# The slicing stage of a graph transformer: a bias folded into the weights, three copies moved between engines, and a second accumulator

## The chip, the cores and the metric

The kernel runs on one core of one Trainium2 chip. The metric is the time of one execution on the device in microseconds, as the median of several runs. Engines are called TensorE (PE in the profile, PEld its weight loads), VectorE (DVE), ScalarE (ACT), GpSimd (POOL) and SyncE (SP, which here only issues transfers). They run their own instruction streams in order and wait for each other on semaphores.

## The reference

Two layers of graph network and feed-forward follow each other on 8 graphs of 1024 nodes with 128 features. The change touches only the beginning of the last feed-forward, which assigns each node softly to 64 slices in each of 8 heads. Its input is a layer norm without gain or bias over the 128 features:

```python
m = jnp.mean(x, axis=-1, keepdims=True)
v = jnp.var(x, axis=-1, keepdims=True)
x = (x - m) / jnp.sqrt(v + 1e-5)
fx = (x @ W_fx.T + b_fx).reshape(B, N, H, P).transpose(0, 2, 1, 3)
xm = (x @ W_x.T + b_x).reshape(B, N, H, P).transpose(0, 2, 1, 3)
temp = jnp.maximum(temperature, 1e-06)
sw = jax.nn.softmax((xm @ W_slice.T + b_slice) / temp, axis=-1)
snorm = sw.sum(2)
st = jnp.einsum('bhnc,bhng->bhgc', fx, sw) / (snorm + 1e-05)[..., None]
```

The rest of the feed-forward works on `st` (8 x 64 slices, 512 channels), and `sw` is used again at the very end to spread the result over the nodes.

## The kernel before

The program is a row of stages with a barrier behind each: a front stage, an attention stage, the slicing stage (from line 1446 on), a stage on the slice tokens and an output stage. The change lies in `slicing_stage` alone. All numbers are fp32.

**What is prepared.** W_x and W_slice act one behind the other without anything between, so they are multiplied once into a matrix `Wc` of 128 x 512 (8 heads x 64 slices), scaled by 1/temperature. A second set of eight matmuls makes the 512 biases, `bias`, the same on each partition. SP first issues seven loads of weights (`w_loaded`), then X of each graph (512 KB) into one buffer that lies in the memory of ST.

**The loop.** Graph i has eight tiles of 128 nodes; n = 8i + t counts the tiles. Each engine runs its own order, written out by hand:

- VectorE `norm_x` (statistics of a whole graph, eight `bn_stats` and six small operations), GpSimd `power` (variance to -1/2, L132), VectorE `make_shift`, ScalarE `apply` (eight operations, L1665: `xn` = X * rstd + shift; a 129th column of `xn` is always one).
- TensorE `xn_transposes` (eight, L94, into the PSUM tile TP), ScalarE `copy_xnT`.
- For each tile: TensorE `logits` (L1576, into one of two PSUM tiles LG), VectorE `lift` (adds `bias` out of PSUM into `SW`, L1723, and takes the maximum of each head's 64 slices, L1726), GpSimd `centre` (subtracts the maximum, L1529), ScalarE `exponent` (L1660), VectorE `invert` (sum L1732 and reciprocal L1734), GpSimd `scale` (L1535). Then TensorE `use`, four tiles later (LAG): four matmuls of `SW` with `xn` into the accumulator XS (L1586; the 129th column sums `SW`) and four transposes of `SW` (L1590), which ScalarE copies to SWT (L1646).
- Once a graph is through: VectorE `slice_sums` (L1740 to L1742) divides XS by its 129th column, TensorE `xs_transposes` turns it (four transposes and four more for the 129th column, L1598 and L1600), ScalarE copies both (L1650, and snT in L1651).

The order interleaves two graphs. At t = 1 VectorE does `norm_x` of the next graph, at t = 3 to 5 ScalarE its `apply`, at t = 6 TensorE its `xn_transposes`, while t = 0 to 3 still serve `use` of the graph before. `slice_sums` of the graph before stands in VectorE's order between `lift` and `invert` at t = 3. There is one XS, so `use` of a graph's tile 0 waits for `slice_sums` of the graph before (`xs_ready`).

**The end.** `slice_tokens` multiplies the slice sums by W_fx (`wfx`, L1612) and adds the sums of the weights times `b_fx` (one row, L1615); ScalarE copies the four results into ST (L1656).

Of the kernel before, what the change touches and what calls it, by code (L numbers as in the profile page):

```python
# [6 lines left out]
ALU = mybir.AluOpType  # L7
# [3 lines left out]
P = 128  # L11
# [1434 lines left out]
def slicing_stage(nc, x_in, W_x, b_xT, W_sliceT, b_slice, temperature, W_fxT, b_fx, ident, SWT, ST, scratch):  # L1446

    with ExitStack() as ctx:  # L1450
# [4 lines left out]
        wx = scratch[0:SP_, 0:SH * P].rearrange("c (h d) -> c h d", h=SH)  # L1455
        bx = scratch[0:SP_, SH * P:2 * SH * P].rearrange("c (h d) -> c h d", h=SH)
        bxc, wsl = sb("bxc", [SP_, SH]), sb("wsl", [SP_, G_N])
        bsl, temp = sb("bsl", [P, G_N]), sb("temp", [P, SH])
        Wc, bias = sb("Wc", [P, INNER]), sb("bias", [P, INNER])
        wfx, bfx = sb("wfx", [P, INNER]), sb("bfx", [1, INNER])  # L1460
        power = sb("power", [P, T])
        X = ST[:, 0:KT // 2, :, :].rearrange("p k b g -> p (k b g)").rearrange("p (t d) -> p t d", t=T)
        xn = [sb(f"xn{u}", [P, T, D + 1]) for u in range(2)]
# [5 lines left out]
        xs = ST[:, KT // 2:KT, :, :].rearrange("p k b g -> p (k b g)")[:, 0:KT * (D + 1)].rearrange("p (k d) -> p k d", k=KT)  # L1469
        snT = sb("snT", [1, KT, B, P])  # L1470
        XST = scratch[:, 0:KT * B * P].rearrange("p (k b j) -> p k b j", k=KT, b=B)
        shift = [sb(f"shift{u}", [P, T]) for u in range(2)]
# [3 lines left out]
        XS = ps("XS", [P, KT, 256])  # L1476
        SP_T = [ps(f"SPT{u}", [P, KT, P]) for u in range(2)]

        shift_ready = sem("shift_ready")
# [3 lines left out]
        lg_psum, lg_read, centred = sem("lg_psum"), sem("lg_read"), sem("centred")  # L1483
# [6 lines left out]
        LOADS = 7  # L1490
        SETUP_STEPS = 4

        def over_graphs(body):
            for i in range(B):
                body(i, i % 2, i == 0, i == B - 1)

        @block.sync
        def _(sp):
            row = lambda b, parts: b.rearrange("(a n) -> a n", a=1).to_broadcast([parts, b.shape[0]])
            sp.dma_start(wx, W_x.rearrange("(h c) d -> c h d", c=SP_)).then_inc(w_loaded, 16)  # L1500
            sp.dma_start(bxc[:, :], b_xT).then_inc(w_loaded, 16)
# [12 lines left out]

        @block.gpsimd
        def _(pool):
            pool.memset(power[:, :], -0.5).then_inc(consts, 1)
            pool.memset(top[0][:, :], -1.0)
            for u in range(2):
                pool.memset(xn[u][:, :, D:D + 1], 1.0).then_inc(consts, 1)  # L1520
            pool.wait_ge(dve_step, 2)
            pool.wait_ge(consts, 3)
            pool.tensor_tensor(temp[:, :], temp[:, :], top[0][:, :], ALU.pow).then_inc(consts, 1)
            norm_in.power(pool, power, 0, 0)

            def centre(i, t):
                k = (T * i + t) % SW_BUFS
                pool.wait_ge(top_ready, T * i + t + 1)
                pool.tensor_tensor(SW[k][:, :, :], SW[k][:, :, :], top[t % 2][:, :].unsqueeze(2).to_broadcast([P, SH, G_N]),  # L1529
                                   ALU.subtract).then_inc(centred, 1)  # L1530

            def scale(i, t):
                k = (T * i + t) % SW_BUFS
                pool.wait_ge(inv_ready, T * i + t + 1)
# [3 lines left out]
            def body(i, u, first, last):  # L1538
                for t in range(T):
                    centre(i, t)  # L1540
                    if t == 0:
                        if not first:
                            scale(i - 1, T - 1)
                    else:
                        scale(i, t - 1)
                    if t == 1 and not last:
                        norm_in.power(pool, power, i + 1, 1 - u)
                if last:
                    scale(i, T - 1)

            over_graphs(body)

        @block.tensor
        def _(pe):
            pe.wait_ge(w_loaded, 16 * LOADS)
            pe.wait_ge(consts, 3)
            for h in range(SH):
                pe.matmul(LG[0][:, h * G_N:(h + 1) * G_N], wx[:, h, :], wsl[:, :], start=True, stop=True)
            pe.wait_ge(dve_step, 1)
            for h in range(SH):  # L1560
                mm = pe.matmul(LG[1][:, h * G_N:(h + 1) * G_N], bx[:, h, :], wsl[:, :], start=True, stop=True)
            mm.then_inc(lg_psum, 1)

            def xn_transposes(i, u):
                pe.wait_ge(xn_ready, T * i + T)
                wait(pe, xsT_ready, i - 1)
                transposes(pe, TP, xn[u][:, :, 0:D], ident)[-1].then_inc(xnT_psum, 1)

            def logits(i, u, t):
                if t == 0:  # L1570
                    pe.wait_ge(xnT_ready, i + 1)
                if t >= 2:
                    pe.wait_ge(lg_read, T * i + t)
                else:
                    pe.wait_ge(lg_read, T * i + t) if not isinstance(i, int) or i > 0 else pe.wait_ge(lg_read, 1)
                pe.matmul(LG[t % 2][:, :], xnT[u][:, t * P:(t + 1) * P], Wc[:, :], start=True, stop=True).then_inc(lg_psum, 1)  # L1576

            def use(i, u, t, first=False):

                n = T * i + t  # L1580
                pe.wait_ge(sw_ready, n + 1)
                if t == 0:
                    wait(pe, xs_ready, i)
                flat = SW[(T * i + t) % SW_BUFS][:, :, :].rearrange("p h g -> p (h g)")
                for k in range(KT):
                    pe.matmul(XS[:, k, 0:D + 1], flat[:, k * P:(k + 1) * P], xn[u][:, t, :], start=(t == 0 and k % 2 == 0),  # L1586
                              stop=(t == T - 1 and k % 2 == 1))
                wait(pe, swT_ready, n - 1)
# [4 lines left out]
            def xs_transposes(i):  # L1593
                pe.wait_ge(xs_ready, i + 1)
                if exists(i + 1):
                    pe.wait_ge(xnT_ready, i + 2)
                for k in range(KT):
                    pe.transpose(TP[:, k, :], xs[:, k, 0:D], ident[:, :])  # L1598
                for k in range(KT):
                    mm = pe.transpose(TP[0:1, KT + k, :], xs[:, k, D:D + 1], ident[:, :])  # L1600
                mm.then_inc(xsT_psum, 1)

            def slice_tokens():
                pe.wait_ge(xsT_ready, B)
                for k in range(KT):
                    outs = []
                    for q in range(2):
                        out = (TP[:, 0:4, :], TP[:, 4:8, :], XS[:, 0:2, :], XS[:, 2:4, :])[k].rearrange("p a n -> p (a n)")
                        outs.append(out[q * SP_:(q + 1) * SP_, :].rearrange("p (b g) -> p b g", b=B))
                    for q, out in enumerate(outs):  # L1610
                        heads, cols = slice((2 * k + q) * SP_, (2 * k + q + 1) * SP_), slice(q * G_N, (q + 1) * G_N)
                        pe.matmul(out, wfx[:, heads], XST[:, k, :, cols], start=True, stop=False)  # L1612
                    for q, out in enumerate(outs):
                        heads, cols = slice((2 * k + q) * SP_, (2 * k + q + 1) * SP_), slice(q * G_N, (q + 1) * G_N)
# [614 lines left out]
```

## Time and profile before

| | before |
|---|---|
| median of 3 runs | 1723.94 us (1722.26 to 1727.1) |
| the profiled execution: time, span | 1726.73 us, 1725.0 us |
| busy share of the span: PE, DVE, ACT, POOL | 85%, 60%, 43%, 42% |
| slicing stage, first load issued to last copy ended | 1295.8 to 1527.3 us |
| maximum, sum, `bn_stats` on VectorE in that stage | 43.9, 43.3, 12.8 us |
| `centre` and `scale` on GpSimd | 66.7 and 66.8 us |
| `exponent`, copies of SWT, `apply` on ScalarE | 40.3, 37.0, 26.8 us |

The busy shares are means over stages with different limits, so they say nothing about this stage; its own windows and waits do. Times in the trace count from the span's start. A matmul in fp32 shows as two records, and VectorE's records may overlap a little, since one operation begins while the last one drains: spacings from start to start are safer than durations. The profiled time is 1.7 us longer than its span.

### The profile page before, as it was taken

How to read it: one execution, taken by the hardware profiler on the slowest of the kernel's cores; microseconds unless marked ns; L12 is line 12 of the kernel's file. 1: busy time of each engine (PE TensorE's matmuls, PEld its weight loads, DVE VectorE, ACT ScalarE, POOL GpSimd, SP SyncE). 2: the span in 40 equal slices, each digit the busy share in tenths (PEclk: the TensorE clock that was granted, in tenths of full speed). 3: DMA queues.
4: the chain of work that ended last, by engine and by line, in shares of the span. 5: the costliest groups of instructions: out<-in, count | busy, mean ns of one | idle time of the engine just before them, and what ended most of it. 6: DMA issues, size and time to landing. Idle time of an engine off the chain costs nothing. (4 is left out here: it accounts for less than half of the span.)

```text
span 1725.0 us, 25174 instructions
## 1 busy us (share of the span) xinstructions
PE 1460.0 (85%) x9082; PEld 838.2 (49%) x9082; DVE 1035.1 (60%) x2242; ACT 736.8 (43%) x1167; POOL 728.0 (42%) x500
## 2 busy tenths in 40 slices
PE   4899997669999999766999988989956888877598
PEld 2455554449999996421222222222214666623278
DVE  2477774323333331376799999998955888715613
ACT  3465546223444443354556545546503556512110
POOL 1137776230000003488878878742324777700000
PEclk9999998889999999788999999999976999968799
DMA  9576642356788774423334334333211000021124
GB/s 301 197 269 214 216 136 77 96 173 179 226 235 226 234 226 132 119 88 107 98 104 131 92 113 131 93 97 98 86 37 42 21 25 25 1 87 21 29 63 135
DMA packets 206861, 214.90 MB, mean 125 GB/s; under 512 B 23426, under 2 KB 164610, under 8 KB 206739
## 3 DMA queue, kind: packets, MB, share of 16 engines
q1 hardware_dynamic: 198546, 196.45, 37.7%
q0 software_dynamic: 8192, 16.86, 3.1%
q8 instruction: 72, 1.18, 0.3%
q14 instruction: 51, 0.41, 0.1%
HBM read 168.18 MB, written 45.07 MB: 124 GB/s over the span
## 5 line engine op out<-in xcount | busy, mean ns | idle before, releaser
L1293 ACT ACTIVATE c_AH<-c_S 128x2048 f32<-128x2048 f32 x128 | 240.5, 1879 | 236.2 <-PE c_S L1190 222.2
L1323 DVE TENSOR_TENSOR c_AH<-c_AH,c_A 128x2048 f32<-128x2048 f32 x128 | 310.5, 2435 | 39.4 <-ACT c_AH L1293 34.6
L1135 POOL DMA_INDIRECT c_G<-ys,slots x112 | 210.4, 1879 | 32.9 <-issue 31.0
L755 ACT ACTIVATE a_A<-a_DG,a_A 128x256 f32<-128x256 f32 (+1 forms) x194 | 94.6, 528 | 238.6 <-PE a_DG L628 200.9
L1190 PE MATMUL c_S<-c_Q,c_K 32*128 32x512 f32 x1024 | 149.7, 655 | 25.2 <-DVE c_K L1380 10.3
L492 POOL DMA_INDIRECT rows<-a_S,a_slots x128 | 133.4, 1042 | 79.8 <-issue 45.5
L628 PE MATMUL a_DG<-a_A 128*128 128x256 f32 (+1 forms) x388 | 131.5, 463 | 40.2 <-ACT a_A L755 31.8
L1215 PE MATMUL c_DG<-c_AH,c_ones 128*32 128x512 f32 x1024 | 140.2, 620 | 24.5 <-DVE c_AH L1323 24.4
L519 POOL DMA_INDIRECT a_A<-ys,slots x16 | 16.2, 1012 | 313.1 <-DMA ys<-a_A 308.5
L1203 PE MATMUL c_YA<-c_AH,c_XT 128*32 128x512 f32 x1024 | 136.7, 615 | 7.0 <-DVE c_XT L1348 7.0
L599 PE MATMUL a_AG<-a_A,x 128*128 128x512 f32 x256 | 114.1, 599 | 5.1 <-DVE a_Z L828 4.5
L1190 PEld LDWEIGHTS c_S<-c_Q,c_K 32*128 32x128 f32 x1024 | 40.9, 186 | 135.0 <-ACT c_AH L1293 60.2
L641 PE MATMUL a_TP<-a_A 128*128 128x128 f32 x816 | 102.7, 280 | 4.2 <-issue 4.1
L641 PEld LDWEIGHTS a_TP<-a_A 128*128 128x128 f32 x816 | 98.2, 196 | 9.7 <-issue 9.6
L641 PE MATMUL a_AG<-a_A 128*128 128x128 f32 x832 | 101.9, 278 | 0.0
L628 PEld LDWEIGHTS a_DG<-a_A 128*128 128x128 f32 x388 | 68.7, 198 | 67.7 <-ACT a_A L755 42.4
L641 PEld LDWEIGHTS a_AG<-a_A 128*128 128x128 f32 x832 | 99.0, 195 | 4.5 <-issue 4.5
L1127 POOL TENSOR_TENSOR c_raw<-c_deg,c_power 128x16 f32<-128x16 f32 x16 | 72.1, 4503 | 64.0 <-DVE c_deg L1338 63.9
L1586 PEld LDWEIGHTS s_XS<-s_xn,s_SW 128*128 128x128 f32 x512 | 68.0, 196 | 48.2 <-POOL s_SW L1535 27.6
L1529 POOL TENSOR_TENSOR s_SW<-s_SW,s_top 128x512 f32<-128x512 f32 x64 | 66.7, 1042 | 42.4 <-DVE s_top L1726 38.8
L628 PE MATMUL a_FG<-a_A 128*128 128x256 f32 (+1 forms) x308 | 84.2, 396 | 0.0
L1586 PE MATMUL s_XS<-s_xn,s_SW 128*128 128x129 f32 x512 | 69.7, 280 | 16.5 <-DVE ST L1742 16.5
(326 smaller groups left out, 2473.3 us busy)
## 6 DMA issues: line engine op xcount, KB each, us to landing
a_A<-in_dram SPq DMA_DIRECT2D x72, 578.0 KB, 4.0
a_A<-in_dram SPq DMA_DIRECT2D x32, 1024.0 KB
c_A<-in_dram SPq DMA_DIRECT2D x128, 256.0 KB
a_A<-rows SPq DMA_DIRECT2D x71, 129.0 KB, 3.3
ys<-a_A SPq DMA_DIRECT2D x71, 128.0 KB, 2.3
a_X<-in_dram SPq DMA_DIRECT2D x8, 512.0 KB
a_R<-in_dram SPq DMA_DIRECT2D x8, 512.0 KB
stream<-a_R SPq DMA_DIRECT2D x8, 512.0 KB
```

The source lines that it names most:

```text
L492: pool.indirect_dma_start(rows, bass.IndirectOffsetOnAxis(ap=slots[:, k, T * i + t:T * i + t + 1], axis=0), S[i % 3][k][:, t, :], None, bo ...
L599: mm = pe.matmul(AG[:, half(h)], F[:, t, :], adj(i)[:, t, half(h)], start=(t == 0), stop=(t == T - 1))
L628: pe.matmul(up_bank(g, f)[:, 0:n], w_of(g)[:, f * P:(f + 1) * P], xT[g % 3][:, 0:n], start=True, stop=True).then_inc(up_psum, 1)
L641: mm = pe.matmul(YB[g % 2][:, t, :], hT[g % 2][:, f, t * P:(t + 1) * P], w_of(g)[:, F_N + FT + f * D:F_N + FT + (f + 1) * D], start=(f == ...
L755: act.activation(hT[g % 2][:, f, 0:size(g)], up_bank(g, f)[:, 0:size(g)], ACT.Gelu, bias=w_of(g)[:, F_N + f:F_N + f + 1]).then_inc(h_ready, 1)
L1135: pool.indirect_dma_start(Gt[k][:, t, :], None, ys, bass.IndirectOffsetOnAxis(ap=slots[:, k, T * i + t:T * i + t + 1], axis=0), bounds_che ...
L1190: mm = pe.matmul(S[:, h, :], K[rows, t * P:(t + 1) * P], Q[rows, cols(half)], start=True, stop=True)
L1203: mm = pe.matmul(YA[h * HD:(h + 1) * HD, half, :], XT[:, t, h * HD:(h + 1) * HD], ah[:, h, :], start=(t == 0), stop=(t == T - 1))
L1215: mm = pe.matmul(DG[h * HD:(h + 1) * HD, :], ones[:, :], ah[:, h, :], start=(t == 0), stop=(t == T - 1))
L1293: act.activation(AH[g % UNITS][:, :, :], S[:, :, :], ACT.Sigmoid, scale=HD ** -0.5).then_inc(att_ready, 1)
L1323: dve.tensor_tensor(ah[:, :, :], ah[:, :, :], A[g % ADJ_BUFS][:, :].unsqueeze(1).to_broadcast([P, HEADS, HALF]), ALU.mult).then_inc(ah_dve, 1)
L1586: pe.matmul(XS[:, k, 0:D + 1], flat[:, k * P:(k + 1) * P], xn[u][:, t, :], start=(t == 0 and k % 2 == 0), stop=(t == T - 1 and k % 2 == 1))
```

## The change

Normalised features sum to zero over the 128 columns, so the last is minus the sum of the others. The change leaves it out: its column of `xn` holds ones (written once by GpSimd), the last row of W_x and of W_fx is subtracted from the other 127 rows, and the bias takes the place of the last row. The bias then comes out of the same matmul.

- **Setup.** X of graph 0 is loaded second; an eighth load brings the last row of W_fx, broadcast to 127 partitions. `b_slice` becomes a 65th row of W_slice. VectorE subtracts (64 x 8 x 127 and 127 x 512); the eight matmuls for `bias`, and the operations that made and read it, are gone. GpSimd does `power` of graph 0 ahead of the power of `temp`.
- **Loop.** ScalarE copies the logits from LG into `SW` (`copy_logits`), one tile ahead of `exponent`; `lift` is the maximum alone. `apply` is on VectorE, 4 + 4 operations of 128 x 127 at t = 4 and 5, and counts two on `xn_ready` in place of eight. `power` stands at t = 2. XS has two tiles, so `use` of tile 0 waits for `slice_sums` of two graphs before; `slice_sums` stands ahead of `lift` at t = 4. The accumulators are 128 wide, and `xs_transposes` needs four transposes.
- **End.** The eight matmuls with `b_fx` and the copy snT are gone.

```diff
-        XS = ps("XS", [P, KT, 256])
+        XS = [ps(f"XS{u}", [P, KT, D]) for u in range(2)]
...
-                if t == 0:
-                    wait(pe, xs_ready, i)
+                if t == 0 and i >= 2:
+                    pe.wait_ge(xs_ready, i - 1)
...
-                        pe.matmul(out, wfx[:, heads], XST[:, k, :, cols], start=True, stop=False)
...
-                        mm = pe.matmul(out, bfx[:, heads], snT[:, k, :, cols], start=False, stop=True)
+                        mm = pe.matmul(out[q * SP_:(q + 1) * SP_, :].rearrange("p (b g) -> p b g", b=B), wfx[:, heads],
+                                       XST[:, k, :, cols], start=True, stop=True)
...
+            def copy_logits(n):
+                act.wait_ge(lg_psum, n + 1)
+                if n >= SW_BUFS:
+                    act.wait_ge(sw_used, n + 1 - SW_BUFS)
+                act.activation(SW[n % SW_BUFS][:, :, :], LG[n % 2][:, :].rearrange("p (h g) -> p h g", h=SH),
+                               ACT.Copy).then_inc(lg_out, 1)
...
-            def apply(i, u, tiles):
-                act.wait_ge(shift_ready, i + 1)
-                for t in tiles:
-                    act.activation(xn[u][:, t, 0:D], X[:, t, :], ACT.Identity, bias=shift[u][:, t:t + 1],
-                                   scale=norm_in.rstd[u][:, t:t + 1]).then_inc(xn_ready, 1)
...
+            def apply(i, part):
                 dve.wait_ge(norm_in.rstd_ready, i + 1)
+                u = i % 2
+                for t in part:
+                    ins = dve.tensor_scalar(xn[u][:, t, 0:LAST], X[:, t, 0:LAST], norm_in.mean[u][:, t:t + 1],
+                                            norm_in.rstd[u][:, t:t + 1], ALU.subtract, ALU.mult)
+                ins.then_inc(xn_ready, 1)
...
+            def lift(n):
+                dve.wait_ge(lg_out, n + 1)
+                if n >= 2:
+                    dve.wait_ge(centred, n - 1)
+                dve.tensor_reduce(top[n % 2][:, :], SW[n % SW_BUFS][:, :, :], AX.X, ALU.max).then_inc(top_ready, 1)
...
                 for t in range(T):
-                    lift(i, t)
-                    if t == LAG - 1 and not first:
+                    n = T * i + t
+                    if t == LAG and i > 0:
                         slice_sums(i - 1)
...
+                    lift(n)
+                    if n > 0:
+                        invert(n - 1)
+                    if t == 1 and i + 1 < B:
+                        norm_x(i + 1)
+                    if t in (4, 5) and i + 1 < B:
+                        apply(i + 1, range(4 * (t - 4), 4 * (t - 4) + 4))
```

How the order moves, at two places of a graph that has one before it and one behind. First VectorE before, from `lift` of tile 3 on (`s_top` is the maximum, `s_total` the sum, `s_sn` and ST the slice sums, `s_shift` the next graph's shift):

```order
L1723 TENSOR_TENSOR s_SW<-s_LG,s_bias 128x512
L1726 TENSOR_REDUCE s_top<-s_SW 128x8
L1740 TENSOR_SCALAR s_sn<-s_XS 128x4
L1741 RECIPROCAL s_sn<-s_sn 128x4
L1742 TENSOR_TENSOR ST<-s_XS,s_sn 128x516
L1732 TENSOR_REDUCE s_total<-s_SW 128x8
L1734 RECIPROCAL s_inv<-s_total 128x8
L1700 SCALAR_TENSOR_TENSOR s_shift<-s_mean,s_rstd 128x8
L1723 TENSOR_TENSOR s_SW<-s_LG,s_bias 128x512
L1726 TENSOR_REDUCE s_top<-s_SW 128x8
L1732 TENSOR_REDUCE s_total<-s_SW 128x8
L1734 RECIPROCAL s_inv<-s_total 128x8
```

VectorE now, from the slice sums on to the second half of `apply`:

```order
L1720 TENSOR_SCALAR s_sn<-s_XS 128x4
L1721 RECIPROCAL s_sn<-s_sn 128x4
L1722 TENSOR_TENSOR ST<-s_XS,s_sn 128x512
L1704 TENSOR_REDUCE s_top<-s_SW 128x8
L1710 TENSOR_REDUCE s_total<-s_SW 128x8
L1713 RECIPROCAL s_inv<-s_total 128x8
L1696 TENSOR_SCALAR s_xn<-ST,s_mean,s_rstd 128x127 x4
L1704 TENSOR_REDUCE s_top<-s_SW 128x8
L1710 TENSOR_REDUCE s_total<-s_SW 128x8
L1713 RECIPROCAL s_inv<-s_total 128x8
L1696 TENSOR_SCALAR s_xn<-ST,s_mean,s_rstd 128x127 x4
```

The bias adds and the shift are gone, the slice sums stand one maximum later, and two groups of four operations of `apply` stand between reciprocals and maxima.

GpSimd before, from `centre` of tile 1 to `scale` of tile 1 (`s_top` is subtracted in `centre`, `s_inv` multiplied in `scale`, `s_rstd` is `power`):

```order
L1529 TENSOR_TENSOR s_SW<-s_SW,s_top 128x512
L1535 TENSOR_TENSOR s_SW<-s_SW,s_inv 128x512
L132 TENSOR_TENSOR s_rstd<-s_ve,s_power 128x8
L1529 TENSOR_TENSOR s_SW<-s_SW,s_top 128x512
L1535 TENSOR_TENSOR s_SW<-s_SW,s_inv 128x512
```

GpSimd now, from `centre` of tile 1 to `centre` of tile 3:

```order
L1533 TENSOR_TENSOR s_SW<-s_SW,s_top 128x512
L1540 TENSOR_TENSOR s_SW<-s_SW,s_inv 128x512
L1533 TENSOR_TENSOR s_SW<-s_SW,s_top 128x512
L1540 TENSOR_TENSOR s_SW<-s_SW,s_inv 128x512
L132 TENSOR_TENSOR s_rstd<-s_ve,s_power 128x8
L1533 TENSOR_TENSOR s_SW<-s_SW,s_top 128x512
```

`power` has moved behind a tile's `centre` and the `scale` of the tile before it.

## Rows read from the trace of the kernel before

**Rows 1.** Windows: stretch, length, busy PE, PEld, DVE, ACT, POOL, clock, DMA.

```profile
1409.00:1432.00 23.00, 19.24 (x126) 14.76 (x124) 20.26 (x50) 12.96 (x27) 17.14 (x17) 1.00 0.08 24
```

**Rows 2.** Waits of TensorE in the stage: total us, times, longest.

```profile
PE s_XS L1586 <- DVE ST L1742: 16.5, 7, 2.7
PE s_TP L94 <- ACT s_xn L1665: 12.3, 8, 2.4
```

**Rows 3.** Timeline of the loop: start, us, engine, line, operation, [idle before <- releaser].

```profile
1334.68 1.09 PE L94 MATMUL s_TP<-ident,s_xn 128*128 128x128 f32 x8 [2.23 <-ACT s_xn L1665]
...
1359.77 1.09 PE L94 MATMUL s_TP<-ident,s_xn 128*128 128x128 f32 x8 [1.02 <-ACT s_xn L1665]
...
1362.48 0.69 DVE L1726 TENSOR_REDUCE s_top<-s_SW 128x8 f32<-128x512 f32 x1
...
1363.25 1.04 POOL L1529 TENSOR_TENSOR s_SW<-s_SW,s_top 128x512 f32<-128x512 f32 x1 [2.26 <-DVE s_top L1726]
...
1364.32 0.63 ACT L1660 ACTIVATE s_SW<-s_SW 128x512 f32<-128x512 f32 x1 [2.27 <-POOL s_SW L1529]
...
1366.86 0.69 DVE L1726 TENSOR_REDUCE s_top<-s_SW 128x8 f32<-128x512 f32 x1
...
1367.46 0.68 DVE L1732 TENSOR_REDUCE s_total<-s_SW 128x8 f32<-128x512 f32 x1
...
1368.30 1.59 DVE L120 BATCH_NORM_STATS2 s_st<-ST 128x6 f32<-128x128 f32 x8
...
1370.66 0.69 DVE L1723 TENSOR_TENSOR s_SW<-s_LG,s_bias 128x512 f32<-128x512 f32 x1
1370.82 1.64 POOL L132 TENSOR_TENSOR s_rstd<-s_ve,s_power 128x8 f32<-128x8 f32 x1 [1.15 <-DVE s_ve L128]
...
1479.93 1.09 PE L94 MATMUL s_TP<-ident,s_xn 128*128 128x128 f32 x8 [1.41 <-ACT s_xn L1665]
```

**Rows 4.** Timeline of VectorE and GpSimd in the attention stage.

```profile
825.14 2.14 DVE L138 TENSOR_SCALAR x<-x,c_imean,c_irstd 128x128 f32<-128x128 f32 x8
...
1086.87 4.44 DVE L138 TENSOR_SCALAR x<-x,c_imean,c_irstd 128x128 f32<-128x128 f32 x8
...
1087.04 2.37 POOL L1164 TENSOR_TENSOR c_R<-c_R,c_shift 128x1024 f32<-128x1024 f32 x1
...
1117.69 2.29 DVE L1323 TENSOR_TENSOR c_AH<-c_AH,c_A 128x2048 f32<-128x2048 f32 x1 [0.90 <-ACT c_AH L1293]
...
1122.72 6.65 DVE L1323 TENSOR_TENSOR c_AH<-c_AH,c_A 128x2048 f32<-128x2048 f32 x2
...
1122.76 4.46 POOL L1142 TENSOR_TENSOR c_G<-c_G 128x1024 f32<-128x1024 f32 x1
1127.29 4.27 POOL L1145 TENSOR_TENSOR x<-x,c_G 128x1024 f32<-128x1024 f32 x1
```

**Rows 5.** Windows: a wait of TensorE in graph 2, and behind it.

```profile
1372.60:1375.30 2.70, 0.07 (x1) 0.00 (x0) 2.56 (x8) 1.11 (x2) 2.70 (x3) 0.96 0.00 0
1375.30:1378.40 3.10, 3.06 (x14) 3.09 (x15) 2.81 (x7) 2.27 (x5) 2.15 (x3) 0.50 0.03 5
```

**Rows 6.** Timeline of the stage's start.

```profile
1311.67 1.97 PE L94 MATMUL s_TP<-ident,s_xn 128*128 128x128 f32 x8 [2.37 <-ACT s_xn L1665]
...
1314.71 1.28 ACT L1660 ACT_TABLE_LOAD   x1
```

**Rows 7.** Timeline of the stage's end.

```profile
1509.72 0.60 PE L1600 MATMUL s_TP<-ident,ST 128*1 128x128 f32 x4
...
1510.85 0.57 ACT L1651 ACTIVATE s_snT<-s_TP 1x512 f32<-1x512 f32 x1
...
1513.27 1.97 PE L1615 MATMUL s_TP<-s_snT,s_bfx 1*64 1x512 f32 x4
...
1515.17 1.98 PE L1612 MATMUL s_TP<-M,s_wfx 128*64 128x512 f32 x4
...
1526.70 0.60 ACT L1656 ACTIVATE ST<-s_XS 128x512 f32<-128x512 f32 x1 [3.21 <-PE s_XS L1615]
```

More of the change, by code:

```diff
@@ L1539, in body @@
                 for t in range(T):
                     centre(i, t)
-                    if t == 0:
-                        if not first:
-                            scale(i - 1, T - 1)
-                    else:
+                    if t > 0:
                         scale(i, t - 1)
[L1546 to L1551, printed above, removed]
+                    elif i > 0:
+                        scale(i - 1, T - 1)
@@ L1553, in _ @@
+                    if t == 2 and i + 1 < B:
+                        norm_in.power(pool, power, i + 1, (i + 1) % 2)
+            scale(B - 1, T - 1)
         @block.tensor
         def _(pe):
[L1555 to L1569, printed above, removed]
+            def fold():
+                pe.wait_ge(w_loaded, 16 * LOADS)
+                pe.wait_ge(consts, CONSTS)
+                pe.wait_ge(folded, 1)
+                for h in range(SH):
+                    mm = pe.matmul(LG[0][:, h * G_N:(h + 1) * G_N], wx[:, h, :], wsl[:, :], start=True, stop=True)
+                mm.then_inc(fold_psum, 1)
@@ L1616, in slice_tokens @@
                     mm.then_inc(st_psum, 1)
-            def body(i, u, first, last):
+            fold()
+            xn_transposes(0)
+            for i in range(B):
                 for t in range(T):
-                    logits(i, u, t)
+                    logits(i, t)
                     if t >= LAG:
-                        use(i, u, t - LAG)
-                    elif not first:
-                        use(i - 1, 1 - u, t - LAG + T)
-                    if t == 4 and not first:
+                        use(i, t - LAG)
+                    elif i > 0:
+                        use(i - 1, t - LAG + T)
+                    if t == 5 and i > 0:
@@ L1681, in body @@
[L1681 to L1690 removed]
+                    if t == 6 and i + 1 < B:
+                        copy_xnT(i + 1)
+            exponent(T * B - 1)
+            for t in range(T - LAG, T):
+                copy_swT(B - 1, t)
@@ L1748, in body @@
+            for i in range(B):
                 for t in range(T):
-                    lift(i, t)
-                    if t == LAG - 1 and not first:
+                    n = T * i + t
+                    if t == LAG and i > 0:
                         slice_sums(i - 1)
-                    if t > 0:
-                        invert(i, t - 1)
-                    elif not first:
-                        invert(i - 1, T - 1)
-                    if t == 1 and not last:
-                        norm_x(i + 1, 1 - u)
@@ L1767 @@
+            invert(T * B - 1)
+            slice_sums(B - 1)
 ROWS_ALL = B * G_N
```

253 lines of the change are left out of this document (115 added, 138 removed).

## The prediction, made before the changed kernel ran

> **What bounds the kernel now.** I read the page's 40 slices first, to find where the slicing stage lies (1295.8 to 1527.3 us, 231 us of the span); then the stage by windows, then what TensorE waits for, then the timeline of one graph. In the middle of the stage [rows 1] TensorE is busy 19.24 of 23 us and VectorE 20.26, ScalarE only 12.96: two engines share the bound, and neither is full. TensorE's two losses are named in [rows 2]: 16.5 us in seven waits for `slice_sums` (2.4 each) and 12.3 in eight for the normalised features. What sets the period is a loop through all engines. From one batch of transposes of xn to the next there are 24.2 us: (1479.93 - 1334.68) / 6, seven batches in all [rows 3].
>
> **The loop after the change.** `apply` goes from ScalarE to VectorE, where it stands in the order behind `invert` of tiles 3 and 4, ahead of `lift` of tiles 5 and 6; `power` goes behind `scale` of tile 1 on GpSimd. Every later step of the graph's end waits for these, so I add up the legs of the new loop, all from [rows 3].
> - Transposes of xn to the maximum of the next graph's tile 1: 1359.77 to 1366.86 is 7.09. VectorE's bias add of 0.69 in it becomes ScalarE's copy out of PSUM, 0.60 by the last row of [rows 7]: 7.0. This leg is TensorE's own work and stays.
> - Maximum of tile 1 to `lift` of tile 2, with sum, reciprocal and `norm_x` between: 1366.86 to 1370.66, 3.8, unchanged.
> - Maximum to `centre`: 1362.48 to 1363.25, 0.77.
> - GpSimd then does `centre` of tile 2, `scale` of tile 1, `power` and only then `centre` of tile 3: 1.04 + 1.04 + 1.64, less some 0.04 of overlap each, 3.6. Before, `power` ran while GpSimd had no tile to work on; now it stands in the way of one.
> - `centre` to Exp 1.07 (1363.25 to 1364.32), Exp 0.63, hand-over 0.04: 1.7. Sum and reciprocal of tile 3: 0.84 (1367.46 to 1368.30).
> - Four operations of `apply`: half of the 2.14 that eight take on VectorE in the attention stage [rows 4], 1.1. The maximum of tile 5 to its neighbour's sum 0.6 (1366.86 to 1367.46), sum and reciprocal of tile 4 0.84, the other four 1.1 and a hand-over of 0.1.
>
> Together 21.4, or 2.8 less than now. What the accumulators save is inside this: `use` of a graph's tile 0 no longer waits for `slice_sums`, but TensorE, with about 19 us of work, then waits that much longer for xn. `slice_sums` itself hides on VectorE behind the product of tile 4, and its place is late by nothing as long as the loop goes through GpSimd.
>
> **What the move costs that the diff doesn't show.** In [rows 4] eight operations of the same kind as `apply` (scalar operands, SBUF to SBUF) take 2.14, and 4.44 where GpSimd begins an addition of 2.37 just behind the first: one of them waited the whole addition. The next rows of [rows 4] show what happens when both queues are full: VectorE's product takes 2.29 alone, two in a row take 6.65, and GpSimd's additions of 2.37 between them are stretched to 4.46 and 4.27; the two engines go in turn, one operation each. ScalarE's `apply` had no such partner. In the new order GpSimd is never idle at these places. At the first four, `centre` of tile 4 is half done (0.45 to wait), and `scale` of tile 3, set free by the reciprocal just ahead, takes its turn behind the first operation: 0.45 + 1.04, 1.5. At the second four `centre` of tile 5 still needs 0.77 + 1.04 - 1.44, 0.4, and `scale` of tile 4 takes its turn: 1.4. The bounds are 0 and some 6 (all eight in turn with a 1.04); two GpSimd operations are queued at each place, so I take 2.9: a period of 24.3.
>
> TensorE then stands still for some 5 us in one piece (24.3 less 19). [rows 5] shows a gap of 2.7 and behind it 3.1 us at the lower of the two clocks, 1.2 GHz, in which TensorE does half: 1.5 lost. Such gaps lowered it in two of the seven graphs; a gap twice as long I count as lowering it each time, and the leg of 7.0 bears it. Bounds 0.5 and 3; I take 1.5: **a period of 25.8**, 1.6 more than now.
>
> **The ends of the stage.** At the start the loads grow from seven to eight, X goes second in SP's queue, and a subtraction of 127 x 512 and one of 64 x 1016 join VectorE; the fold of the bias (eight matmuls and two operations) goes. Eight `apply` of 2.1 replace ScalarE's 3.2, but the power of `temp` now sits beside them on GpSimd. Transposes began at 1311.67 [rows 6]; I take +0.6 between -1 and +2.5. The table load of 1.28 [rows 6], now hidden behind the wait for the first `centre`, stands between the copies of tiles 0 and 1 and the first Exp: +1.1, less about 1 of VectorE work that graph 0 no longer does, and graph 0's own `apply` meets GpSimd as above, +2.9: +3.0 for graph 0.
>
> At the end, the eight matmuls with a single row of `b_fx` go: 1513.27 to 1515.17 is 1.90 for a pair, four pairs 7.6 [rows 7]. The four transposes to one row go (about 0.45, 1509.72 in [rows 7]) and the copy of snT (0.5 of its 0.57). TensorE and ScalarE wait for each other here and for nothing else, so all of **8.5** is gained. The last graph has no `norm_x` and no `apply`; it keeps to TensorE's pace and loses its wait for `slice_sums`, at most 2.4; I take 1.5.
>
> **The sum**, against the profiled execution of 1726.73 us: +0.6 + 3.0 + 6 x 1.6 (9.6) + 1.5 (the clock behind the seventh batch) - 1.5 - 8.5 = +4.7. That execution lay 2.8 above the median of the three, so I add the 4.7 to the median, 1723.94: **1728.6**. A measurement can tell 0.3%, 5.2 us, from no change; the forecast is no change, at the upper edge.
>
> **Rivals.**
> 1. *The operations of `apply` don't meet GpSimd*, since 127 columns may be handled otherwise than the 128 of [rows 4]. For it: no row shows 127. Against it: the same kind of operation, both operands in SBUF. The period is then 21.4, plus 0.4 for a clock that falls in two of seven: six periods give 6 x (21.8 - 24.2) = -14.4; start -0.3, graph 0 +0.1, tail and last graph -10, clock +0.4: -24, **1700**. Chance 0.15.
> [...]
> 2. *VectorE, once it has the port, keeps it for its four operations*, so that only the GpSimd operation in flight is waited for: 0.45 and 0.6 in place of 2.9. Period 24.0 with the clock, start and graph 0 +1.7, then -1.2 + 1.5 - 10: -8, **1716**. Against it: the turns in [rows 4]. Chance 0.12.
> [...]
> 3. *Slower:* the clock stays down through the whole leg of 7.0 behind each batch of transposes, because every graph now has a gap of 5 us where before most had 2.4 and 1.4. If 6 us run at half, 3.0 are lost in place of 1.5: 7 x 1.5 more, +15, **1739**. For it: the stage's start runs low with the engine in use: the transposes take 1.97 in [rows 6] and 1.09 in [rows 3]. Against it: 3.1 in [rows 5]. It decides as soon as the low clock lasts over 3.2 us a graph, where the sum crosses +0.3%. Chance 0.15.
>
> **How the numbers follow.** The forecast has 0.58: in it the clock's and the start's bounds move the sum by some 4.5 either way, which puts about 0.34 within 0.3%, 0.20 above and 0.04 below. Rival 1 is faster (0.15), rival 2 mostly (0.10, 0.02 within), rival 3 slower but for 0.01. Faster 0.29, within 0.3% 0.37, slower 0.34. The range leaves out part of rival 1 below and the worst of rival 3 above: 1704 to 1738.
>
> **What would show it.** Seven batches of transposes of xn 25 to 26.5 us apart, each behind a wait of about 5 us on VectorE's `apply`; no wait of TensorE on `slice_sums`; single operations of `apply` of about 0.8 and 1.3 us among others of 0.34; `power` directly ahead of `centre` of tile 3; a clock below 1 once in every graph; the tail 8 to 9 us shorter. It is wrong if `apply` runs in 1.1 us a half beside GpSimd, or if TensorE comes to xn's transposes without a gap.

## The result, and the profile of the changed kernel

The changed kernel takes 1742.51 us (median of 10 runs, 1734.87 to 1746.59), the kernel before 1723.53 (10 runs, 1717.44 to 1730.86): a ratio of 1.0105, 95% interval 1.0084 to 1.0126, so 18 to 19 us slower. The forecast was 1728.6 in a range from 1704 to 1738, so time and range both missed. The profiled execution took 1734.7 us, its span 1733.0, and is the fastest on record for this kernel; its slicing stage began 8.5 us earlier than in the profile of before (1287.27 against 1295.78), because of stages that the change doesn't touch. The stage itself is therefore what has to be compared, 247.5 us against 231.5. These 15.9 us are most of the difference of the medians; the other 2 to 3 lie in executions of which there is no trace.

| term of the prediction | predicted us | measured us | from |
|---|---|---|---|
| start: first load issued to first transposes of xn | +0.6 | +20.7 | 36.55 against 15.89 |
| graph 0 | +3.0 | +2.0 | 25.04 against 23.01 |
| six periods | +9.6 | +5.7 | 25.16 against 24.2 each |
| seventh batch to the stage's end | -8.5 | -12.5 | 34.9 against 47.4 |
| sum | +4.7 | +15.9 | |

**The start.** From the timeline of the changed kernel's start (start, us, engine, line, operation, [idle before <- releaser]; SPq rows are issues of transfers):

```profile
1287.27 0.74 SPq L1503 DMA_DIRECT2D M<-in_dram  x1
...
1290.92 0.29 SPq L1509 DMA_DIRECT2D s_wfx<-in_dram  x1
...
1292.45 4.25 SPq L1511 DMA_DIRECT2D M<-in_dram  x1
...
1315.48 1.21 DVE L1726 TENSOR_TENSOR M<-M 64x1016 f32<-64x1016 f32 x1 [39.72 <-DMA M<-in_dram]
...
1323.82 1.97 PE L94 MATMUL s_TP<-ident,s_xn 128*128 128x128 f32 x8 [2.93 <-DVE s_xn L1696]
...
1331.34 1.28 ACT L1659 ACT_TABLE_LOAD   x1
```

The nine loads are issued within 9.5 us (the rows show three), but VectorE's first operation comes 28.2 us after the first issue: it waits for a transfer. L1509 and L1511 are the two loads onto 127 partitions. From VectorE's first operation to the transposes, where the prediction had looked, it takes 8.3 us. The last two rows answer to [rows 6]: the table load is exposed, as predicted (the first Exp starts behind it, at 1332.63, though `centre` of its tile ended at 1331.45).

Windows of the changed kernel (columns as in [rows 1]): the wait at the start; a whole period; TensorE's wait for xn at its end, and what lies behind it; the last matmuls.

```profile
1294.00:1315.00 21.00, 0.00 (x0) 0.00 (x0) 0.00 (x0) 0.00 (x0) 0.00 (x0) 0.50 0.06 25
1399.73:1424.56 24.83, 20.71 (x125) 16.10 (x125) 18.59 (x50) 14.88 (x26) 17.86 (x17) 0.92 0.07 22
1420.44:1424.56 4.12, 0.01 (x2) 0.01 (x1) 4.09 (x11) 2.40 (x5) 2.20 (x3) 0.94 0.00 0
1424.56:1428.50 3.94, 3.94 (x17) 3.18 (x18) 1.33 (x3) 1.59 (x3) 2.04 (x2) 0.63 0.45 133
1530.40:1534.70 4.30, 3.65 (x16) 1.06 (x16) 0.00 (x0) 2.36 (x4) 0.00 (x0) 1.00 0.00 0
```

In the first row no engine works, and the transfers move 25 GB/s at a share of 0.06. These are 256 packets, nearly all of 2 KB; their own times are 6.4% of the 16 DMA engines' 21.00 us, 21.5 us together, about as long as the stretch itself. The share is a mean over the 16, and no view gives one engine by itself, so how the loads are spread over them is not shown. Two times 254 KB at 25 GB/s are 20.8 us. The second row answers to [rows 1], whose 23.00 us are not quite a period: ScalarE now has more work and VectorE less, and TensorE is busy longer, with a granted clock of 0.92 in place of 1.00. The third and fourth rows answer to [rows 5], the last to [rows 7].

**The loop.** The lines that answer to [rows 3], from one batch of transposes to the next:

```profile
1399.73 1.63 PE L94 MATMUL s_TP<-ident,s_xn 128*128 128x128 f32 x8 [4.12 <-DVE s_xn L1696]
...
1408.40 0.69 DVE L1704 TENSOR_REDUCE s_top<-s_SW 128x8 f32<-128x512 f32 x1 [0.67 <-ACT s_SW L1641]
...
1412.20 0.68 DVE L1704 TENSOR_REDUCE s_top<-s_SW 128x8 f32<-128x512 f32 x1
...
1412.96 1.04 POOL L1533 TENSOR_TENSOR s_SW<-s_SW,s_top 128x512 f32<-128x512 f32 x1 [1.74 <-DVE s_top L1704]
...
1414.96 1.64 POOL L132 TENSOR_TENSOR s_rstd<-s_ve,s_power 128x8 f32<-128x8 f32 x1
...
1416.56 1.04 POOL L1533 TENSOR_TENSOR s_SW<-s_SW,s_top 128x512 f32<-128x512 f32 x1
...
1419.14 2.06 DVE L1696 TENSOR_SCALAR s_xn<-ST,s_mean,s_rstd 128x127 f32<-128x127 f32 x4
...
1422.53 1.97 DVE L1696 TENSOR_SCALAR s_xn<-ST,s_mean,s_rstd 128x127 f32<-128x127 f32 x4
...
1424.56 1.97 PE L94 MATMUL s_TP<-ident,s_xn 128*128 128x128 f32 x8 [4.11 <-DVE s_xn L1696]
```

The legs are there almost to the tenth: 8.67 from the batch to the maximum of tile 1 (predicted 7.0 and 1.5 for the clock), 3.80 to the next maximum (3.8), 3.60 from `centre` to `centre` with `power` between (3.6). This period of 24.83 is a little shorter than the mean of 25.16. Four operations of `apply` take 2.0 a half. Single ones in this graph take 0.55 and 1.08 us among others of 0.33; over the whole stage (shortest, median, longest in ns):

```profile
L1696 DVE TENSOR_SCALAR s_xn<-ST,s_mean,s_rstd x64: 330/344/1081, 1321.6 to 1499.4; 128x127 f32<-128x127 f32 x64
```

That is the turn with GpSimd of [rows 4], one operation of `apply` against one of 1.04.

The waits that answer to [rows 2] (total us, times, longest):

```profile
PE s_TP L94 <- DVE s_xn L1696: 32.0, 8, 4.3
PE s_XS L1587 <- POOL s_SW L1540: 3.1, 3, 1.5
```

The wait for `slice_sums`, 16.5 us in [rows 2], has gone; the wait for xn has grown from 12.3 to 32.0, to 4.1 in one piece per graph, where the prediction had some 5. Behind it the clock is at 0.63 over 3.94 us, so at 0.50 for most of it. The views give the granted clock as a share of the full one and not in GHz: what they show of the prediction's lower clock is the 0.50 of [rows 5].

### The profile page after: what moved, and what is told of

It is laid out like the page before. It is cut to its first block and busy times, and to the rows that moved or that the text cites. A ratio compares the mean times of both kernels' runs of the same rounds, so it can differ in the third digit from the quotient of the medians.

```text
span 1733.0 us, 25032 instructions
## 1 busy us (share of the span) xinstructions
PE 1449.0 (84%) x9018; PEld 838.4 (48%) x9018; DVE 1012.5 (58%) x2234; ACT 745.7 (43%) x1159; POOL 723.0 (42%) x502
## 5 line engine op out<-in xcount | busy, mean ns | idle before, releaser
L1135 POOL DMA_INDIRECT c_G<-ys,slots x112 | 202.2, 1805 | 32.9 <-issue 31.0
L1215 PEld LDWEIGHTS c_DG<-c_AH,c_ones 128*32 128x32 f32 x1024 | 20.4, 109 | 127.4 <-issue 87.2
```

Source lines behind the costliest of these rows:

```text
L1135: pool.indirect_dma_start(Gt[k][:, t, :], None, ys, bass.IndirectOffsetOnAxis(ap=slots[:, k, T * i + t:T * i + t + 1], axis=0), bounds_che ...
L1215: mm = pe.matmul(DG[h * HD:(h + 1) * HD, :], ones[:, :], ah[:, h, :], start=(t == 0), stop=(t == T - 1))
```

## Experiments on the start

All five start from the changed kernel or the kernel before, and none leaves any work out. Only the first has a ratio; of the others there is one execution each, so they are read by their starts. First, both loads on 128 partitions, with the row of `b_fx` loaded later:

```diff
-sp.dma_start(wfx[0:LAST, :], W_fxT[0:LAST, :]).then_inc(w_loaded, 16)
-sp.dma_start(wfx[LAST:P, :], row(b_fx, 1)).then_inc(w_loaded, 16)
-sp.dma_start(wlast[0:LAST, :], W_fxT[LAST:P, :].to_broadcast([LAST, INNER])).then_inc(w_loaded, 16)
+sp.dma_start(wfx[:, :], W_fxT[:, :]).then_inc(w_loaded, 16)
+sp.dma_start(wlast[:, :], W_fxT[LAST:P, :].to_broadcast([P, INNER])).then_inc(w_loaded, 16)
+sp.wait_ge(wfx_ready, 1)
+sp.dma_start(wfx[LAST:P, :], row(b_fx, 1)).then_inc(bfx_loaded, 16)
...
```

> The changed kernel with both W_fx loads on all 128 partitions (the last row comes out as zero and the row of b_fx is loaded into it after the subtraction, off the path). Same result is computed. Theory A (a load onto 127 partitions runs at some 25 GB/s, 10 us each, whatever it reads): both loads take 1 us each, the stretch from the first load issued to the first transposes of xn falls from 36.6 us to 17 to 19, and the whole from 1742.5 to 1723 to 1725. Theory B (only the broadcast of one row of DRAM to many partitions is slow): that load stays at 10 us on 128 partitions too; stretch 26 to 28, whole 1733. Theory C (X in second place in SP's queue, or the eighth load, makes the start late): stretch stays at 36, whole 1742.

Ratio to the kernel before 0.9993 (0.9977 to 1.0010): the 1% is gone. The timeline of its start:

```profile
1288.35 0.74 SPq L1504 DMA_DIRECT2D M<-in_dram  x1
...
1296.11 1.21 DVE L1729 TENSOR_TENSOR M<-M 64x1016 f32<-64x1016 f32 x1 [19.28 <-DMA M<-in_dram]
...
1304.43 1.97 PE L94 MATMUL s_TP<-ident,s_xn 128*128 128x128 f32 x8 [2.91 <-DVE s_xn L1699]
```

The start is 16.1 us, 0.2 more than before. B falls, since the broadcast is still there, and so does C for X, which is still second. The edit also takes the load of `b_fx` out of the first queue; that this is not what helped is shown by the run with 112 and 15 rows below, which leaves it there. Now `wlast` alone with 128 rows, W_fx still with 127:

```diff
-sp.dma_start(wlast[0:LAST, :], W_fxT[LAST:P, :].to_broadcast([LAST, INNER])).then_inc(w_loaded, 16)
+sp.dma_start(wlast[:, :], W_fxT[LAST:P, :].to_broadcast([P, INNER])).then_inc(w_loaded, 16)
```

> The changed kernel with only the broadcast of the last row of W_fx on 128 partitions instead of 127; the load of the other 127 rows is left as it is. Same result. Theory A (127 partitions are slow): one slow load of 10 us is left, stretch from first load to first transposes 26 to 28 us. Theory B (the broadcast is slow): nothing changes, 36. The other way round, if the broadcast is slow only on 127 partitions and W_fx's 127 rows are not: 17 to 19.

Its start:

```profile
1287.09 0.74 SPq L1503 DMA_DIRECT2D M<-in_dram  x1
...
1313.74 1.97 PE L94 MATMUL s_TP<-ident,s_xn 128*128 128x128 f32 x8 [2.92 <-DVE s_xn L1696]
```

26.65 us, so 9.9 less than with both slow and 10.6 more than with none. The same rows in two pieces, `wlast` likewise:

```diff
-sp.dma_start(wfx[0:LAST, :], W_fxT[0:LAST, :]).then_inc(w_loaded, 16)
+sp.dma_start(wfx[0:112, :], W_fxT[0:112, :]).then_inc(w_loaded, 16)
+sp.dma_start(wfx[112:LAST, :], W_fxT[112:LAST, :]).then_inc(w_loaded, 16)
...
```

> The changed kernel with each of the two loads onto 127 partitions issued as 112 rows and 15 rows; the same rows land in the same places. Theory A in the form that the row count has no factor by which it can be dealt out to several DMA engines (112 = 16 x 7, 15 = 15 x 1, 127 is prime): all four loads are quick, stretch 18 to 20 us with two more issues of 0.3 to 0.6 on SP. In the form that any load that leaves partition 127 out is slow: stays at 36.

Its start:

```profile
1284.71 0.74 SPq L1503 DMA_DIRECT2D M<-in_dram  x1
...
1301.42 1.97 PE L94 MATMUL s_TP<-ident,s_xn 128*128 128x128 f32 x8 [2.92 <-DVE s_xn L1698]
```

16.7 us, with two loads more than in the changed kernel: leaving partition 127 out does no harm, nor does the number of loads; 127 rows in one transfer do. The share of 0.06 and the starts of 36.6 us with two such loads, 26.7 with one and 16.7 with none agree. That it comes from how rows are dealt out to DMA engines, as this form of theory A has it, is the author's guess: what is shown is that 127 rows are slow and that 128, or 112 and 15, are not.

And the same edit in the kernel before, W_fx as 127 rows and 1 row:

> The kernel before with one edit: W_fx is loaded as 127 rows and 1 row instead of 128. Same result. Theory A: its start, 15.9 us from the first load to the first transposes, grows by 8 to 10, and the whole from 1723.5 to 1732 to 1734. Theories B and C: 16 to 16.5, 1724.

```profile
1283.29 0.74 SPq L1500 DMA_DIRECT2D M<-in_dram  x1
...
1310.34 1.97 PE L94 MATMUL s_TP<-ident,s_xn 128*128 128x128 f32 x8 [1.89 <-ACT s_xn L1666]
```

27.05 us against 15.9: 11.2 more, somewhat above the 8 to 10 expected. X stands behind the slow load in SP's queue here, but VectorE waits only 0.42 us for it once the weights are there; what else makes up the excess is not shown. The one execution took 1724.03 us beside a median of 1718.41 for the kernel before, so 5.6 more, but the kernel before itself lay between 1714 and 1724 there.

Last, the changed kernel with its slow loads on a semaphore of their own and the subtraction at the end of graph 0, so that nobody waits for them at first:

> The changed kernel with its loads on 127 partitions as they are, but on a semaphore of their own and with the subtraction put behind the last lift of graph 0, so that nobody waits for them at the start. Same result. Theory A: the start falls from 36.6 us to 15 to 16.5, as with 128 partitions, and both loads still run for some 20 us in the background. If they hold the one DMA engine that X of graph 1 also needs, that load lands up to 10 us later, norm_x of graph 1 waits, and graph 0 takes 27 to 31 us instead of 24.7; if not, 24.5 to 25.5.

```profile
1287.33 0.74 SPq L1504 DMA_DIRECT2D M<-in_dram  x1
...
1301.32 1.97 PE L94 MATMUL s_TP<-ident,s_xn 128*128 128x128 f32 x8 [2.62 <-DVE s_xn L1697]
...
1317.20 1.64 DVE L120 BATCH_NORM_STATS2 s_st<-ST 128x6 f32<-128x128 f32 x8 [5.49 <-DMA ST<-stream]
...
1331.98 1.32 PE L94 MATMUL s_TP<-ident,s_xn 128*128 128x128 f32 x8 [4.09 <-DVE s_xn L1697]
```

The start falls to 14.0 us, but graph 0 takes 30.7: X of graph 1, issued at 1301.29, is there only when VectorE goes on at 1317.20. From 1308 to 1311 us the transfers move 174 GB/s at a share of 0.57, then until 1317 again 23 GB/s at 0.06: most of X goes past the slow loads, and a last part, 66 packets of under 2 KB, comes only behind 52 larger ones, with their end. Whether they meet on one DMA engine, as the expectation supposes, no view shows. So not waiting hid the slow transfers only until the next load was needed.

## Experiments on the loop

These build on the kernel with both loads on 128 partitions; its period is (1480.88 - 1329.11) / 6 = 25.3 us. First `power` back to its old place on GpSimd (`t == 2` becomes `t == 1`):

> The kernel with both loads on 128 partitions, and power back behind scale of tile 0 instead of tile 1 on GpSimd. Same result. Loop theory (the period is the sum of the legs through all engines, 24.8 where the clock comes back soonest): power then waits for VectorE's statistics and ends 0.9 us after centre of tile 2 could start, but no longer stands ahead of centre of tile 3; that centre starts 0.65 us earlier against the batch of transposes. Period 24.7 against 25.3 on average, six periods 4 us shorter, TensorE's wait on apply 3.4 us instead of 4.1. Rival (the period is set by work on GpSimd or VectorE and not by the loop): no change, 25.3.

Period (1488.20 - 1341.68) / 6 = 24.4, wait 3.8: a gain of 0.9, where the loop theory had 0.6. Part of it lies in the first of the six alone, 22.9 us, which runs behind a shorter wait (2.5 us) and a batch at full clock. The other five are 24.7 against 25.2, a gain of 0.5. Then `apply` one tile earlier on VectorE as well (`t in (4, 5)` becomes `t in (3, 4)`):

> As the run with power behind scale of tile 0, and the two halves of apply one tile earlier in VectorE's order (behind invert of tiles 2 and 3 instead of 3 and 4). Same result. Loop theory: the batch of transposes comes some 2.3 us earlier in each graph; TensorE's wait on apply falls from 4.1 to 1.5 to 2.5, period 22.5 to 23.2, six periods 13 to 17 us shorter than the 151.8 of the kernel with both loads on 128 partitions. If the lower clock behind each batch is owed to the length of that wait, batches of transposes take 1.1 us instead of 1.97 in most graphs. Rival (lift of tile 4, now 2 us later, takes the wait's place through centre, exponent and the copies of the logits): period 24.5 to 25.

```profile
PE s_TP L1601 <- DVE ST L1725: 13.2, 7, 2.0
PE s_TP L94 <- DVE s_xn L1699: 3.4, 2, 2.9
```

Period (1460.79 - 1324.38) / 6 = 22.7, batches of 1.04 to 1.09 us but for one of 1.48: the wait for xn is nearly gone (1.5 to 2.5 had been expected), and a new one for `slice_sums` (1.9 a graph, in front of `xs_transposes`) is late next, since the first half of `apply` now stands ahead of it. The one execution took 1694.49 us. With `apply` on ScalarE instead:

> The kernel with both loads on 128 partitions, and apply back on ScalarE at t = 3 to 5 (with VectorE's shift at t = 3), power left at t = 2. Same result. Loop theory: the port turns (1.8 us a graph) and the two places in VectorE's order go, ScalarE's last two applies come some 2 us earlier than VectorE's: period 23 to 23.6 against 25.3, TensorE's wait 2 to 2.6. Rival (only the port turns matter): period 23.5 to 23.6 with a wait on the shift instead. If moving apply to VectorE cost nothing, the period stays at 25.3.

Period (1475.77 - 1331.60) / 6 = 24.0, with a wait of 2.4: faster than on VectorE by 1.3, but 0.4 above the expected. Batches take from 1.09 to 1.97, so the clock still falls in most graphs. The waits were sized rightly, the clock behind them was not; this run doesn't separate the turns with GpSimd (the expectation's port turns) from the places in the order.

**One accumulator.** The run that was to show the second accumulator as worthless showed it as harmful:

```diff
-if t == 0 and i >= 2:
-    pe.wait_ge(xs_ready, i - 1)
+if t == 0 and i >= 1:
+    pe.wait_ge(xs_ready, i)
...
-pe.matmul(XS[i % 2][:, k, :], ...)
+pe.matmul(XS[0][:, k, :], ...)
...
```

> The kernel with both loads on 128 partitions, but with one accumulator for the slice sums instead of two: use of a graph's tile 0 waits again for slice_sums of the graph before. Same result. Loop theory: slice_sums ends on VectorE at about the time at which TensorE comes to that use, so 0.3 to 1 us of wait comes back there and goes from the wait on apply: period 25.3, as with two; the second accumulator has bought nothing, since its 2.4 us a graph went into the wait on apply. Rival (the accumulator's wait is on the loop): 1.5 to 2.5 us more a period, 27 to 27.8.

Its waits of TensorE, and windows of four graphs from batch to batch and of one wait for `slice_sums` with what lies behind it:

```profile
PE s_XS L1589 <- DVE ST L1725: 15.8, 7, 2.4
PE s_TP L94 <- DVE s_xn L1699: 10.6, 7, 4.3
```

```profile
1359.35:1382.47 23.12, 19.24 (x126) 14.85 (x124) 18.54 (x50) 15.72 (x27) 17.89 (x17) 1.00 0.08 24
1382.47:1405.64 23.17, 19.28 (x125) 14.90 (x125) 18.60 (x50) 15.12 (x26) 17.88 (x17) 1.00 0.08 24
1405.64:1429.08 23.44, 20.82 (x125) 16.33 (x125) 18.68 (x50) 14.66 (x26) 17.88 (x17) 0.93 0.08 23
1452.63:1476.20 23.57, 20.95 (x125) 16.02 (x125) 18.70 (x50) 15.12 (x27) 17.88 (x17) 0.93 0.08 23
1417.50:1421.00 3.50, 1.06 (x5) 0.26 (x3) 2.94 (x9) 1.60 (x3) 3.50 (x4) 0.97 0.00 0
1421.00:1424.50 3.50, 3.50 (x14) 3.15 (x15) 2.36 (x5) 1.22 (x2) 3.50 (x4) 0.55 0.00 0
```

Both theories missed: the period is (1476.20 - 1333.61) / 6 = 23.8, not 25.3 and not 27. With two accumulators TensorE waits once, for 4.1 us ahead of xn's transposes; with one it waits twice, some 2.3 and up to 1.4. In two of these graphs the clock stays at full; where it falls (last two rows), it falls behind the wait for `slice_sums`, where TensorE is early anyway, and the wait for xn shrinks to 0.17 instead: 23.5 against 23.1. In the changed kernel it falls behind the transposes of xn, on the loop. The same kernel against the kernel before, with four executions:

> The kernel with both loads on 128 partitions and one accumulator, once more for its time in rounds. If its shorter period (23.8 against 25.3 in the two profiles) is what the kernel does, its median lies 8 to 10 us below the kernel before, ratio 0.994 to 0.996, where with two accumulators it was 0.9993. If the profile showed a chance hit, 0.999.

0.9911 (0.9883 to 0.9940), below the expected 0.994 to 0.996 and well apart from the 0.9993 with two. That the clock is the cause, and not something that goes along with it, the next run tells, which only adds work:

```diff
-pe.wait_ge(xn_ready, 2 * i + 2)
 if i >= 2:
     pe.wait_ge(xsT_ready, i - 1)
+if i >= 1:
+    for k in range(22):
+        pe.transpose(TP[:, k % T, :], ident[:, :], ident[:, :])
+pe.wait_ge(xn_ready, 2 * i + 2)
```

> The kernel with both loads on 128 partitions, and with 22 useless transposes of the identity into TP ahead of each batch of transposes of xn but the first: they fill some 3.1 of the 4.1 us in which TensorE stands still there, and are overwritten. Same result, more work. Clock theory (the gap of 4.1 us in one piece lowers the clock, and what it lowers lies on the loop: 2.1 us a graph): batches of xn take 1.1 us instead of 1.97, period 23.0 to 23.5 instead of 25.3, whole 10 to 14 us shorter than with two accumulators and no filling, 1704 to 1708. Rival (the period is longer with two accumulators for another reason, the lower clock only goes along with the gap): batches at 1.1 us or not, period 25 or more; if the filling ends late, longer still.

```profile
1326.80 1.09 PE L94 MATMUL s_TP<-ident,s_xn 128*128 128x128 f32 x8 [1.91 <-DVE s_xn L1702]
...
1393.00 2.62 PE L1571 MATMUL s_TP<-ident 128*128 128x128 f32 x22 [0.85 <-ACT M L1656]
1396.27 1.09 PE L94 MATMUL s_TP<-ident,s_xn 128*128 128x128 f32 x8 [0.65 <-DVE s_xn L1702]
...
1465.74 1.09 PE L94 MATMUL s_TP<-ident,s_xn 128*128 128x128 f32 x8 [0.65 <-DVE s_xn L1702]
```

Useless work of 2.62 us a graph makes the kernel faster: period (1465.74 - 1326.80) / 6 = 23.16, ratio to the kernel before 0.9909 (0.9872 to 0.9945). The granted clock is 1.00 over all six periods. That is the loop at full clock, and the predicted legs of 21.4 with 1.8 of turns with GpSimd give 23.2. The clock's price in the changed kernel is then 25.16 - 23.16 = 2.0 a graph.

## The end of the stage

The same eight matmuls with W_fx ran at two speeds, which the prediction had not seen. The window of the kernel before from the first of them to the last copy (32 records, two to a matmul):

```profile
1511.20:1527.30 16.10, 15.18 (x32) 2.25 (x32) 0.00 (x0) 2.61 (x5) 0.00 (x0) 0.51 0.00 1
```

From the start of the first to the end of the last copy these are 15.8 us at a clock of 0.51, against 4.3 at 1.00 in the profile of the changed kernel. So the prediction's 7.6 for the eight matmuls with b_fx were priced at the lower clock, and 3.9 more came off those that stayed. A run left the eight with b_fx out:

> The kernel before without the eight matmuls that add b_fx at the end (the slice tokens lack b_fx, so the output is not the reference's); everything else, the four transposes to one row and the copy of snT with them, stays. It asks why the same eight matmuls with W_fx take 7.9 us at the end of the kernel before and 3.9 in the changed one. Theory D (the matmuls with a single row in keep the clock at 1.2 GHz): without them the eight with W_fx run at full clock, 3.9 to 4.3 us to the end of the last copy instead of 15.8, whole -11.5. Theory E (the longer wait ahead of them, 1.15 us instead of 0.69, has set the clock low): 7.9 to 8.5 us, whole -7.5.

```profile
1499.10:1502.40 3.30, 3.25 (x8) 0.92 (x10) 0.00 (x0) 0.60 (x1) 0.00 (x0) 0.54 0.00 0
1502.40:1505.20 2.80, 2.10 (x10) 0.53 (x6) 0.00 (x0) 1.79 (x3) 0.00 (x0) 0.93 0.00 0
```

6.0 us, between the two: the clock is low at first and then comes back, which it doesn't in 15.8 us when matmuls of a single row stand between. For Theory E this is no evidence. The kernel with both loads on 128 partitions waits 0.69 us there, as the changed kernel does, and its eight matmuls also take 6.0 us (1511.85 to 1517.82, clock 0.71). Over the profiles of all kernels without the b_fx matmuls the stretch takes 4.3 us in eight and 6.0 in six, five of these behind the wait of 0.69; in the two with them it takes 15.8. Theory D fits so far as the low clock lasts only where those matmuls stand between, but this run missed its 4.3. Whether the single row keeps it low or the mere number or pace of matmuls, and what decides between 4.3 and 6.0, is open.

## All of it together

Both loads on 128 partitions, unwaited at the start; an Exp on one column first; `power` at t = 1; `apply` at t = 3, four tiles on VectorE and four on ScalarE (the last two lines, with the shift as bias); `slice_sums` ahead of VectorE's four:

```diff
+act.activation(warm[:, :], power[:, 0:1], ACT.Exp)
...
-if t in (4, 5) and i + 1 < B:
-    apply(i + 1, range(4 * (t - 4), 4 * (t - 4) + 4))
+if t == LAG - 1 and i > 0:
+    slice_sums(i - 1)
+if t == 3 and i + 1 < B:
+    apply(i + 1, range(4))
...
+if t == 3 and i + 1 < B:
+    apply(i + 1, range(4, T))
```

> All that the runs so far point to, same result: both loads of W_fx on 128 partitions and with a semaphore of their own, the subtraction behind lift of tile 0 of graph 0; an Exp on one column ahead of ScalarE's first apply, so that the table load lies under the loads; power behind scale of tile 0; apply at t = 3 only, half of it (4 tiles) on VectorE and half on ScalarE; slice_sums ahead of VectorE's half. Loop theory: xn is ready some 2 us before TensorE comes for it, period 20.7 to 21.3 against 22.7 in the run with apply one tile earlier; start 14 to 15.5 us; 1.2 us less behind the table load: 1678 to 1686, ratio to the kernel before 0.975 to 0.982. Rival (GpSimd, 17.9 us of work a graph in two short turns a tile, or the maxima on VectorE take over): period 22 to 22.7, whole 1690 to 1695.

> The combined kernel without its changes at the start: loads of W_fx and subtraction as in the run with both loads on 128 partitions, no early Exp. Same result. Loop theory: period 20.7 to 21.3, batches of transposes of 1.0 to 1.1 us (full clock) without a wait on apply, whole 3 us above the combined kernel. Rival: 22 to 22.7.

```profile
1286.46:1300.14 13.68, 3.65 (x17) 3.49 (x17) 5.33 (x23) 3.13 (x6) 4.45 (x8) 0.50 0.36 98
1300.14:1321.08 20.94, 16.97 (x59) 10.59 (x60) 13.26 (x36) 9.51 (x18) 11.11 (x10) 0.71 0.14 40
1363.52:1384.43 20.91, 19.23 (x125) 14.98 (x125) 16.79 (x46) 16.00 (x31) 17.78 (x18) 1.00 0.09 26
```

1681.63 us, ratio 0.9767 (0.9743 to 0.9792): 2.3% faster than the kernel before. Start 13.7, graph 0 20.9, period 21.0 at full clock with TensorE busy 19.23 of 20.91. Without its changes at the start it has the same period (21.0), and its one execution took 1683.39 us. So the change, with whole loads and an order that keeps TensorE supplied, is part of a faster kernel. How much of the 2.3% is the change's own and how much the order's is not shown: no run gives the kernel before such an order.

## Why the prediction was wrong, step by step

- **Start, "+0.6 between -1 and +2.5": this step failed**, by 20 us. The prediction names the eighth load but gives its transfer no price, and that W_fx's own load went from 128 to 127 rows it doesn't name, though it stood in the diff. The two loads took some 10 us each, and VectorE's first operation waited for both: +20.7. No row of before shows a load on 127 partitions, so the bound of +2.5 rested on nothing measured. With whole loads the term is +0.2.
- **Legs of 21.4: right** (filled: 23.16 less 1.8 of turns with GpSimd). The second accumulator's gain did go into the wait for xn, as written.
- **Turns with GpSimd 2.9: mis-sized, 1.8.** The two operations that meet GpSimd take 0.55 and 1.08 where 0.8 and 1.3 were predicted; 0.46 and 1.04 of GpSimd's operations were still to run, but only 0.22 and 0.75 were lost. Where the rest went is not shown; in [rows 4] nearly the whole addition was lost (4.44 - 2.14 = 2.30 of 2.37). Rival 1 falls: 127 columns meet GpSimd as 128 do. Rival 2 falls with the 1.08, since a second GpSimd operation was waited for. That the two engines share a port, as rival 2 words it, no run shows; the runs show the longer operations.
- **Clock 1.5: mis-sized, 2.0.** Behind the batches of graphs 2 and 5 the low clock lasted longer (periods of 26.0 and 25.9 where the others are 24.5 to 24.8), part of rival 3, which by itself was not what missed. That TensorE's second wait, for `slice_sums`, had kept this gap short and the clock up was not seen.
- **Graph 0, +3.0: +2.0**, which the smaller turns with GpSimd account for (2.9 less 1.8); the exposed table load is there at 1331.34.
- **End, -8.5: -12.5.** From the seventh batch to the first matmul with W_fx it takes 30.61 us against 31.55, so 0.9 less, as the prediction's terms for this stretch give together (+1.5 - 1.5 - 0.9). The surplus is the clock of the remaining matmuls, and part of it is luck of this profile: with whole loads they took 6.0 us and the term is -10.4.

In the profile of the kernel with whole loads the four terms are +0.2 + 1.7 + 6.5 - 10.4 = -2.0 us, 0.12%, which agrees with its 0.9993 (0.9977 to 1.0010). Against that profile the prediction's +4.7 is 6.7 too slow, mostly from the periods and the end; its answer, no change, is what was measured there.

## What to carry to other kernels

Look at the row count of every transfer that a diff changes: 128 rows, or 112 and 15, cost the start 0.2 and 0.8 us here and 127 cost some 10 us each, and a load that follows can be late too (VectorE waited 5.49 us for X of graph 1). Before removing a wait of TensorE, see where its time will be waited instead: two short waits can be cheaper than one long, if the clock falls behind the long one on the loop (a period of 23.8 against 25.3 here). Read the granted clock of a stretch before pricing what is taken out of it or left in.

## What the runs showed of the hardware that was not expected

One row fewer made a load of 256 KB last some 10 us (25 GB/s at a DMA share of 0.06). Twenty-two useless transposes a graph took 2.1 us off a period of 25.3. A stretch of sixteen matmuls, half of them with a single row, ran at a clock of 0.51 through its 15.8 us; without the single-row ones the clock was 0.54 over the first 3.3 us and 0.93 over the next 2.8. The same eight matmuls behind the same wait of 0.69 us took 4.3 us in some runs and 6.0 in others.
